# Moving the norms of a window-attention block: first centring pair in banks 6 and 7, first norm in the rounds, second norm's variances next to its squares

**Trace summary.** The page is one execution under the profiler, slowest core; times in us unless marked ns, Lnnn a source line. Parts: engine busy times, 40 slices in busy tenths (PEclk is TensorE's granted clock), DMA queues, the critical chain, the costliest instruction groups (busy, mean ns, idle before and its releaser), DMA issues.

```text
span 1554.2 us, 41661 instructions; the slowest of 8 cores (1539.8 to 1554.2 us)
## 1 busy us (share of the span) xinstructions
PE 1246.6 (80%) x18314; PEld 623.0 (40%) x18362; DVE 1031.4 (66%) x1840; ACT 824.9 (53%) x1266; POOL 272.3 (18%) x151
## 2 busy tenths in 40 slices
PE   1587988888898879797979888888888887955983
PEld 1254443435353535353534434353535353512331
DVE  4145676767676777676767667676767676766843
ACT  0335555565646464746564655656564647434655
POOL 0212031212122222222221202121212222010000
PEclk9989999999999999999999999999999899966997
DMA  2000000000000000000010101000000000065896
GB/s 49 28 2 30 2 29 1 26 29 29 28 30 29 29 28 29 28 29 29 2 55 2 56 1 42 16 29 28 30 28 30 28 29 1 30 161 110 258 262 161
DMA packets 43560, 71.74 MB, mean 46 GB/s; under 512 B 4716, under 2 KB 39156, under 8 KB 39412
## 3 DMA queue, kind: packets, MB, share of 16 engines
q1 hardware_dynamic: 39692, 52.14, 11.9%
q10 hardware_dynamic: 3688, 16.93, 2.7%
HBM read 34.84 MB, written 33.62 MB: 44 GB/s over the span
## 4 chain that ended last, share of the span: by engine, by line
PE 50%; DVE 31%; issue 7%; SPq 4%; ACT 3%; DMA 2%; ACTq 1%; POOL 1%; another core or an unknown queue 1%; DVEq 0%; POOLq 0%
PE ps L643 8%; PE ps L656 7%; PE ps L461 6%; PE ps L563 5%; DVE f L1056 4%; PE ps L502 4%; DVE rows_in L1056 3%; DVE mx L1039 3%; SPq L340 3%; DVE den_b L1159 3%; DVE den_t L1155 3%; PE ps L512 2%; PE ps L551 2%; PE ps L471 2%; PE ps L527 2%
## 5 line engine op out<-in xcount | busy, mean ns | idle before, releaser
L379 POOL TENSOR_TENSOR rstd<-var,half_neg 128x32 f32<-128x32 f32 x32 | 174.9, 5466 | 808.4 <-DVE var L1019 808.4
L844 ACT ACTIVATE rows_in<-ps 128x512 f32<-128x512 f32 x256 | 139.0, 595 | 277.0 <-PE ps L563 276.9
L1039 DVE TENSOR_REDUCE mx<-ps 128x8 bf16<-128x512 f32 x256 | 167.1, 684 | 91.6 <-PE ps L533 91.0
L890 ACT ACTIVATE rows_in<-ps,hidden 128x512 f32<-128x512 f32 x256 | 156.9, 687 | 114.8 <-PE ps L643 114.8
L1056 DVE SCALAR_TENSOR_TENSOR rows_in<-rows_in,channels 128x1024 f32<-128x1024 f32 x128 | 163.3, 1276 | 1.1
L1056 DVE SCALAR_TENSOR_TENSOR f<-x,channels,f 128x1024 f32<-128x1024 f32 x128 | 162.4, 1276 | 1.1
L643 PE MATMUL ps<-z,w 64*128 64x512 f32 x512 | 152.1, 720 | 8.2 <-DVE z L1107 8.2
L563 PE MATMUL ps<-rows_in 32*64 32x128 f32 x4096 | 143.2, 277 | 0.0
L1155 DVE STREAM_TRANSPOSE den_t<-ps 128x256 f32<-128x256 f32 x128 | 57.0, 445 | 126.2 <-PE ps L585 126.2
L783 ACT ACTIVATE rows_in<-ps,vecs,qmask 128x512 f32<-128x512 f32 x128 | 99.5, 777 | 67.3 <-PE ps L502 65.6
L527 PE MATMUL ps<-bias_g,ident_bf 128*128 128x512 bf16 x256 | 90.4, 396 | 47.1 <-DVE mx L1039 42.9
(11 more groups left out here) (195 smaller groups left out, 1927.0 us busy)
## 6 DMA issues: line engine op xcount, KB each, us to landing
rows_out<-in_x SPq DMA_DIRECT2D x16, 1024.0 KB, 5.0
out<-rows_out SPq DMA_DIRECT2D x56, 192.0 KB
rows_in<-y_scratch SPq DMA_DIRECT2D x10, 1024.0 KB, 9.7
y_scratch<-f ACTq DMA_DIRECT2D x8, 1024.0 KB, 4.1
y_scratch<-rows_in ACTq DMA_DIRECT2D x7, 1024.0 KB, 4.0
rows_in<-y_scratch SPq DMA_DIRECT2D x3, 896.0 KB, 11.6
rows_in<-y_scratch SPq DMA_DIRECT2D x3, 768.0 KB, 14.5
out<-rows_out SPq DMA_DIRECT2D x28, 60.0 KB
```

What stands on the lines that cost most here:

```text
L379: return tt(rstd[:], var[:], half_neg[:], ALU.pow).then_inc(S[signal], 1)
L844: actf(prob[:, 2 * (i % 2) + hp, :], ps[:, s_bank + hp, :], ACT.Exp).then_inc(S["exp_done"], 1)
L890: actf(hid[:, k % 2, j, :], ps[:, f_banks[j], :], ACT.Gelu, bias=b_1[:, j // 2:j // 2 + 1]).then_inc(S["gelu_done"], 1)
L1039: V.tensor_reduce(mx[:, 8 * n:8 * n + 8], ps[:, s_bank + n % 2, :].rearrange("p (w m) -> p w m", w=8), AX.X, ALU.max).then_inc(S["guard_ma ...
```

**Timings so far.**

| | us |
|---|---|
| median of 3 runs | 1553.34 (1551.48 to 1553.59) |
| the profiled execution: its time | 1555.97 |
| its span on the slowest core, core 4 | 1554.2 |
| spans of the 8 cores | 1539.8 to 1554.2 |
| TensorE busy, core 4 | 1246.6 (80%) |
| VectorE busy | 1031.4 (66%) |
| ScalarE busy | 824.9 (53%) |
| GpSimd busy | 272.3 (18%) |

**Computes.**

```python
xn  = layernorm(x, norm1_g, norm1_b)            # over 64 channels, first norm
qkv = windows(xn) @ qkv_w + qkv_b                # 8x8 windows, 4 heads of 16
att = softmax(q @ k.T * scale + bias)
x1  = x + unwindows((att @ v) @ proj_w + proj_b)
xn  = layernorm(x1, norm2_g, norm2_b)            # second norm
y   = x1 + gelu(xn @ ffn_w1 + b1) @ ffn_w2 + b2 + depthwise3x3(x1) + dw_b
out = low_pass(y, filters from mean(y)) + y * (lamb_h + 1)
```

**Patch.** The first pair of centring products of both norms goes to banks 6 and 7 in place of 0 and 1. In the rounds both centring pairs of the first norm stand ahead of quad 1's scores, with its four squares behind the exponentials of quad 0. Its sums of squares stand in quad 1, its variances behind the first normalisation, and the transpose of its rstd behind the fourth in place of the sixth. All four spreads and multiplications of the first norm are in quads 5 and 6; before, two were in quad 6 and two in the second stretch. In the second stretch the projection of chunk 2 stands ahead of `guard(g, 1, 0)`, the variances of the second norm one row maximum later in VectorE's order, and the wait for v and k of the next tile behind the first centring pair.

```diff
-STATS_AT = 2
-SPREAD_AT = 6
+TURN_AT = 3
+SPREAD_AT = 5
 def norm_events():
-        order += [("scale1", t + 1, 0), ("scale1", t + 1, 1)] * more
+        order += [("scale1", t + 1, k) for k in range(NCH)] * more
         order += [("mean2", t, k) for k in range(NCH)]
-        order += [("scale1", t + 1, 2), ("scale1", t + 1, 3)] * more
...
-        number[event], bank[event] = n, event[2] % 2
+        number[event], bank[event] = n, event[2] % 2 + (6 if by == "squared" and event[2] < 2 else 0)
 def project_qk(g, k):
-                pe.wait_ge(S["ln_read"], NORM_READ["scale1", g, max(k, 1)])
+                pe.wait_ge(S["ln_read"], NORM_READ["scale1", g, NCH - 1 if g else max(k, 1)])
 # TensorE, rounds
-                    if more and i < 2:
-                        if i == 0:
-                            pe.wait_ge(S["x_loaded"], 16 * T + 32)
-                            if T:
-                                pe.wait_ge(S["f_ready"], 4 * T)
-                        norm_centre("mean1", T + 1, i, x_chunk)
-                    if more and i == STATS_AT:
-                        norm_stats(first_norm(T + 1))
+                    if more and i == 0:
+                        pe.wait_ge(S["x_loaded"], 16 * T + 32)
+                        pe.wait_ge(S["q_ready"], 8 * T + 8)
+                        pe.wait_ge(S["v_ready"], 4 * T + 4)
+                        norm_centre("mean1", T + 1, 0, x_chunk)
+                        if T:
+                            pe.wait_ge(S["f_ready"], 4 * T)
+                        norm_centre("mean1", T + 1, 1, x_chunk)
                     if more and i == QUADS - 1:
                         project_qk(T + 1, 0)
+                    if more and i in (1, 2):
+                        pe.wait_ge(S["squared"], NORM_READ["mean1", T + 1, i - 1])
                     if i:
                         values(i - 1)
+                    if more and i == 1:
+                        norm_stats(first_norm(T + 1))
                     if i >= 2:
                         project(i - 2)
-                    if more and i == SPREAD_AT:
-                        norm_spread("scale1", T + 1, 0)
-                        norm_spread("scale1", T + 1, 1)
+                    if more and i in (SPREAD_AT, SPREAD_AT + 1):
+                        for k in range(2):
+                            norm_spread("scale1", T + 1, 2 * (i - SPREAD_AT) + k)
 # TensorE, second stretch
                 pe.wait_ge(S["x1_ready"], 4 * T + 4)
-                if more:
+                norm_centre("mean2", T, 0, lambda k: x1_chunk(T, k))
+                if more:
+                    guard(g, 0, 1)
                     pe.wait_ge(S["v_ready"], 4 * g + 2)
                     pe.wait_ge(S["k_ready"], 4 * g + 2)
-                norm_centre("mean2", T, 0, lambda k: x1_chunk(T, k))
-                if more:
-                    guard(g, 0, 1)
                 norm_centre("mean2", T, 1, lambda k: x1_chunk(T, k))
                 if more:
-                    norm_spread("scale1", g, 2)
-                    norm_spread("scale1", g, 3)
+                    pe.wait_ge(S["squared"], NORM_READ["mean2", T, 1])
+                    project_qk(g, 2)
                     guard(g, 1, 0)
-                    project_qk(g, 2)
                 norm_stats(second_norm(T), 8 * g + 4 if more else 0)
 # ScalarE, rounds
-                    if more and i < 2:
-                        for k in (2 * i, 2 * i + 1):
+                    if more and i == 0:
+                        for k in range(NCH):
                             square("mean1", g, k)
 # VectorE, rounds
-                    if more and i == STATS_AT:
+                    if more and i in (SPREAD_AT, SPREAD_AT + 1):
+                        for k in range(2):
+                            apply1(g, 2 * (i - SPREAD_AT) + k)
+                    normalise(i)
+                    if more and i == 0:
                         variance(first_norm(g))
-                    if more and i == SPREAD_AT:
-                        apply1(g, 0)
-                        apply1(g, 1)
-                    normalise(i)
+                    if more and i == TURN_AT:
+                        dve.wait_ge(S["rstd_ready"], g + 1)
+                        turn_rstd(first_norm(g), 0)
...
-                    if more and i == SPREAD_AT - 1:
-                        dve.wait_ge(S["rstd_ready"], g + 1)
-                        turn_rstd(first_norm(g), 0)
 # VectorE, second stretch
                 next_max(0, 0, 1)
-                next_max(0, 2)
-                if more:
-                    apply1(g, 2)
-                    apply1(g, 3)
-                next_max(0, 3)
-                next_max(1, 0)
+                next_max(0, 2, 3)
+                next_max(1, 0, 1)
                 variance(second_norm(T))
-                next_max(1, 1, 2, 3)
+                next_max(1, 2, 3)
```

More of the change, by code:

```diff
@@ L67, in norm_events @@
         order += [("mean1", t + 1, k) for k in range(NCH)] * more
-        order += [("scale1", t + 1, 0), ("scale1", t + 1, 1)] * more
+        order += [("scale1", t + 1, k) for k in range(NCH)] * more
         order += [("mean2", t, k) for k in range(NCH)]
-        order += [("scale1", t + 1, 2), ("scale1", t + 1, 3)] * more
         order += [("scale2", t, k) for k in range(NCH)]
     number, bank, read, before = {}, {}, {}, {}
-    last, count = [None, None], {"squared": 0, "ln_read": 0}
+    last, count = [None] * 8, {"squared": 0, "ln_read": 0}
     for n, event in enumerate(order):
         by = "squared" if event[0].startswith("mean") else "ln_read"
-        number[event], bank[event] = n, event[2] % 2
+        number[event], bank[event] = n, event[2] % 2 + (6 if by == "squared" and event[2] < 2 else 0)
         count[by] += 1
@@ L478, in norm_spread @@
                 bank_free((kind, t, k))
-                if kind == "scale1" and k >= 2:
-                    pe.wait_ge(S[("v_ready", "k_ready")[k % 2]], 4 * t + 2)
                 mm(ps[:, NORM_BANK[kind, t, k], :], pick_row[:, k, :], rstd_rows[:, 0 if kind == "scale1" else 1, :],
@@ L670, in _ @@
                 project_v(0, k)
+            pe.wait_ge(S["v_ready"], 2)
+            pe.wait_ge(S["k_ready"], 2)
             norm_spread("scale1", 0, 2)
@@ L689, in _ @@
                 pe.wait_ge(S["x1_ready"], 4 * T + 4)
-                if more:
-                    pe.wait_ge(S["v_ready"], 4 * g + 2)
-                    pe.wait_ge(S["k_ready"], 4 * g + 2)
                 norm_centre("mean2", T, 0, lambda k: x1_chunk(T, k))
@@ L695, in _ @@
                     guard(g, 0, 1)
+                    pe.wait_ge(S["v_ready"], 4 * g + 2)
+                    pe.wait_ge(S["k_ready"], 4 * g + 2)
                 norm_centre("mean2", T, 1, lambda k: x1_chunk(T, k))
                 if more:
-                    norm_spread("scale1", g, 2)
-                    norm_spread("scale1", g, 3)
+                    pe.wait_ge(S["squared"], NORM_READ["mean2", T, 1])
+                    project_qk(g, 2)
                     guard(g, 1, 0)
-                    project_qk(g, 2)
                 norm_stats(second_norm(T), 8 * g + 4 if more else 0)
```

**Predicted.** It took TensorE-ScalarE hand-overs to pace the second stretch and a nearly always busy VectorE the rounds; 3 us less and about 0.5 us more gave 2.5 us x 15 = 37 us, so 1516 us, range 1498 to 1545.

**Outcome.** Faster: a run takes 4.4% less time than it did.

The changed kernel took 1484.6 us, the median of four runs (1481.98 to 1486.07), beside 1552.41 us for the kernel before in the same comparison: a ratio of 0.9563, with a 95% interval of 0.955 to 0.9577, so 4.4% faster.

What follows compares the result with a forecast made beforehand.

Steps and rivals of the forecast that it cites:

- both terms of the sum: Per tile, 3 us less in the second stretch and about 0.5 us more in the rounds, over 15 tiles.
- the 3 us for the second stretch: Second stretch: of about 4 us by which the second norm's variances come earlier, about 3 us a tile are kept.
- The second norm's variances come about 4 us earlier: Second stretch: variances, at 804.51 before, come about 4 us earlier; GpSimd's power and row maxima follow, then ScalarE's takes bind.
- GpSimd's root is still in time for the earlier transpose: Rounds: the root, ended 4.1 us before the transpose, should still be in time with the transpose two quads earlier.
- VectorE is nearly always busy in the rounds: Rounds: VectorE carries an extra 1.27 us multiplication; rounds stay or lose up to 1 us, summed as about 0.5 us more.
- The give-back that the forecast named: Rounds: earlier start of the centring and variances taken in a gap return about as much as the 1.27 us multiplication.
- let TensorE lose its wait of 2.59 us for the rstd: Rounds: TensorE's 2.59 us wait for the transposed rstd goes, since the transpose stands two quads earlier.
- the rival: Rounds lose 1.27 us plus another microsecond of waiting, second stretch returns only 1.27 us: 1 us x 15, 1568 us; slower 0.06.
- Only fifteen equal tiles were summed: Whole kernel: 2.5 us a tile times 15 of the 16 tiles, which have the changed order, makes 37 us.

**Why the prediction was wrong.**

The forecast was 1516 us, in a range of 1498 to 1545 us; 1484.6 us were measured, 13 us below the range. The direction and the kind of gain were right. The step that failed is the size of both terms of the sum, most of all the 3 us for the second stretch, which measured 3.96 us; and the two ends of the kernel and the feed-forward part had no term.

**What made the kernel faster.** Two gains add up and a third part gives some back.

- The first norm's earlier start in the rounds (first centring pair in banks 6 and 7, sums of squares in quad 1, transposed rstd after the fourth normalisation, first spreads in quad 5) made about 50 us: alone on the kernel before it gave a ratio of 0.9663 (0.9639 to 0.9688). A tile's rounds fell from 43.25 to 39.66 us, and all of it is time in which VectorE had waited. 2.13 us stood behind the transposed rstd: TensorE had waited 2.59 us for it, though GpSimd had it ready 4.1 us earlier, and VectorE then waited 2.31 us for the values behind that. 1.06 us stood behind the banks: the first centring pair had waited 1.23 us until VectorE had added the last feed-forward outputs out of the same two banks. 0.40 us is another wait of VectorE for values, 0.62 us before and 0.22 us after. No run changes these banks alone; in the changed kernel with the order at the head of the rounds put back and the banks kept, VectorE's wait for the first values stayed at its shorter length of 3.00 us (4.06 us before), which speaks for the banks.
- With the second norm's banks and the order changed as well (all of the change but the moved half of the products), the kernel took 1476.0 us, 25 to 27 us less again, by the ratios or by the medians. In the changed kernel, with the second norm's banks alone put back it took 1519.7 us, 35 us more; with the order of the second stretch alone put back it took 1484.9 us, the same. So it is the banks: the first centring no longer waits for ScalarE's copy of v, nor the second pair for the squares of the first.
- The other half of the first norm's products, moved from the second stretch into the rounds, cost 8.6 us: the kernel without that part was the faster one, 1476.0 beside 1484.6 us.

**Step by step.**

- *The second norm's variances come about 4 us earlier; ScalarE's takes of q, k and v then bind, so about 3 us of it stay.* The mechanism was right: of the stretch from x1 to the second norm's first spread (the head, 19.36 us before and 15.70 us after) ScalarE is busy for 14.93 and 14.89 us. The term was too small. The head gave 3.66 us in a tile at full clock and 3.96 us in the mean of all cores and tiles; before, 13 of 112 heads ran at a lower clock and took 21.7 us in their mean, after the change 10 did and took 15.7 us. That is 15 x 0.96 = 14 us of the error. The variances came 4.66 us earlier.
- *GpSimd's root is still in time for the earlier transpose.* It was: it ended at 732.96 us, VectorE's transpose started at 734.02 us without a wait.
- *VectorE is nearly always busy in the rounds and carries the extra multiplication of 1.27 us; the earlier start and the variances in a gap give back about as much; the rounds stay, or lose up to 1 us, taken as 0.5 us more.* The net was 0.35 us less at full clock and 0.02 us more in the mean, so the bound held and the term was off by 0.5 us, 7 us in all. That it came out so near was luck. VectorE was busy for only 32.96 of the 43.25 us. The give-back that the forecast named is there, 1.06 us of earlier start and 0.40 us of gap, and so is the multiplication, 1.20 us. But it let TensorE lose its wait of 2.59 us for the rstd and put nothing down for it: VectorE's wait behind it went as well, 2.13 us. And it put nothing down for the projection that holds the values until all four multiplications are done, and kept it for the rival alone, as one microsecond: it was 1.98 us. With the values put ahead of that projection the changed kernel took 1454.9 us, and VectorE's idle time of 2.23 us was gone. The two omissions are of nearly the same size and opposite signs.
- *Only fifteen equal tiles were summed.* The way to tile 0's x1, with the first norm of tile 0 and the first rounds, fell by 5.1 us in the mean of the cores and the part behind the last periods by 1.4 us: 6.5 us that no term stood for. In the prologue TensorE had waited 2.61 us for squares before the second centring pair; with two more banks this wait was gone, and on core 4 its first spread came at 54.29 in place of 56.91 us (2.9 us earlier in the mean of the cores). The other 2.3 us lie in tile 0's rounds.
- *The rival, slower at 1568 us:* the extra multiplication and the wait behind it are real and cost more than the rival gave them (3.26 us in place of 2.27 us a tile); it fell because the first norm's earlier start had cleared 3.59 us from the same rounds, and the second stretch gave 3.96 us and not 1.27 us.

The sum with the measured terms: 37 us forecast, 14 us more in the head, 7 us more in the rounds, 6.5 us at the ends, 2 us in the feed-forward part (0.12 us a tile), together 66.5 us; the mean span fell by 67.0 us.

The Trainium skill, in "PSUM — Partial Sum Buffer", section "PSUM bank collisions raise a hardware error", tells to guard PSUM by semaphores per bank and quadrant, not by address. The kernel's waits go by bank, and that is what made the choice of banks worth time here: two products with nothing in common waited for each other by way of a bank. No run here leaves such a guard out; what the guards of two banks cost the second norm is shown, 1.50 us in a tile at full clock.

**What to carry to other kernels.**

When a wait of one engine goes, look for the wait of the engine behind it: here 2.59 us on TensorE and 2.31 us on VectorE were two ends of the same hand-over, and the rounds got 2.13 us shorter with them. On an in-order engine a step that waits should stand behind work that others wait for; a single projection moved behind the values was worth 30 us. And before work is moved between two stretches, ask which engine fills each: VectorE had the room in the head of the second stretch, where ScalarE is busy for 14.89 of 15.70 us and VectorE for 8.81 us, and less in the rounds, where it is busy for 34.16 of 42.90 us.

**What the runs showed of the hardware.**

The same wait cost differently from tile to tile, by TensorE's clock. In the changed kernel TensorE waits 1.92 us before the last quad's projection in each of the first 14 tiles of every core (1.92 or 1.93 us). In the tile at 634 to 677 us the clock stayed at 1.00, that is at 2.4 GHz, and the rounds took 42.90 us; a tile later it took 44.24 us:

```profile
711.92:743.14 31.22, 30.12 (x590) 18.11 (x588) 24.98 (x47) 13.55 (x22) 8.62 (x6) 1.00 0.09 36
743.14:745.14 2.00, 0.08 (x4) 0.00 (x0) 1.95 (x3) 1.08 (x2) 0.00 (x0) 1.00 0.04 8
745.14:748.50 3.36, 3.36 (x48) 1.26 (x48) 0.00 (x0) 1.71 (x3) 0.00 (x0) 0.57 0.00 0
748.50:756.16 7.66, 7.32 (x140) 4.33 (x136) 7.23 (x14) 5.24 (x8) 0.00 (x0) 0.97 0.01 2
```

TensorE was busy for 0.08 of 2.00 us, and the clock granted right behind was 0.57 on average, near the lower of its two levels (1.2 GHz), for 3.36 us. In the tile at 634 to 677 us TensorE was busy for the same 0.08 of 2.00 us, and the clock behind was 1.00. The kernel before had the same behind its waits for ScalarE's squares: in one tile (875 to 897 us) the head took 21.96 us at a mean clock of 0.83 in place of 19.36 us. The Trainium skill, in "TensorE: Matmul & The Clock Gate", section "What's actually happening", has it that the slow clock is the default and that activity releases it; by that rule a wait can cost again behind itself. These two tiles agree, with 1.3 and 2.6 us, and the tile at 634 to 677 us shows that it need not.

Over all 8 cores and 14 tiles 69 of 112 rounds of the changed kernel ran in part at the lower clock. With the values put ahead of the waiting projection none of 112 did, and all took 40.91 to 40.93 us. So the wait cost 1.98 us at full clock and 2.70 us in the mean.

Which tiles and which cores pay is not in the program: cores with the same instructions fell to the lower clock in different tiles, and with the order at the head of the rounds put back in the changed kernel, core 4 did so in the rounds of one tile of 14 (span 1485.9 us) and core 3 in those of 8 (1500.1 us). As the slowest core is the metric, one tile at full clock times 15 gives a poor size: by it the products put back in the second stretch should have given 22 us, and 8.6 us were measured; the order put back in the rounds should have cost 16 us, and 19 us were measured. Why one core falls and another doesn't was not settled.
